# GNN layer on one core: the last two tiles' aggregation placed behind the last degrees, on the joined sum

**Profiler page.** One profiled execution on the slowest core, in us unless ns is written; L12 is line 12 of the kernel. 1 busy time (PEld: TensorE's weight loads), 2 busy tenths in 40 slices (PEclk: granted clock), 3 DMA queues, 4 the chain that ended last, 5 costly groups with the idle time before them and its releaser, 6 DMA issues.

```text
span 645.1 us, 6402 instructions
## 1 busy us (share of the span) xinstructions
PE 548.5 (85%) x2606; PEld 187.2 (29%) x2606; DVE 556.6 (86%) x332; ACT 49.5 (8%) x88; POOL 3.6 (1%) x23
## 2 busy tenths in 40 slices
PE   3699999788797986889788797887988998999897
PEld 3453332222222222222222232222322442322222
DVE  5799998968989599895998959899597999999897
ACT  5540000000000000000000000000002311000000
POOL 2000000000000000000000000000000000000000
PEclk9699999999898999989999899989999998999999
DMA  9999999999999999999999999999999999999994
GB/s 369 441 427 422 436 433 429 431 431 435 433 433 429 432 433 433 433 430 433 429 433 433 431 435 427 435 433 431 433 429 435 432 428 434 418 430 426 429 417 181
DMA packets 13404, 272.83 MB, mean 423 GB/s; under 512 B 1616, under 2 KB 1872, under 8 KB 3920
## 3 DMA queue, kind: packets, MB, share of 16 engines
q1 hardware_dynamic: 11664, 269.49, 97.4%
q10 hardware_dynamic: 1728, 3.18, 1.3%
HBM read 270.57 MB, written 2.10 MB: 423 GB/s over the span
## 4 chain that ended last, share of the span: by engine, by line
DMA 56%; PE 35%; DVE 7%; issue 1%; ACT 0%; SPq 0%; ACTq 0%; DVEq 0%
DMA ring<-adj 49%; PE agg L603 22%; PE x_tr L626 5%; DVE acc L451 4%; DMA ring<-adj_parts 4%; PE agg L614 4%; DMA w_rows<-w 3%; PE p_mm L577 1%; DVE lead L451 1%; PE x_tr L667 1%; PE deg L655 0%; PE h_tr L565 0%; PE x_tr L635 0%; DVE tmp_sb L480 0%; DVE tmp_sb L486 0%
## 5 line engine op out<-in xcount | busy, mean ns | idle before, releaser
L603 PE MATMUL agg<-ring,proj 128*64 128x512 f32 x1792 | 407.7, 609 | 61.9 <-DMA ring<-adj 60.0
L451 DVE TENSOR_TENSOR acc<-acc,ring 128x2048 f32<-128x2048 f32 x148 | 339.3, 2292 | 46.9 <-DMA ring<-adj 40.8
L603 PEld LDWEIGHTS agg<-ring,proj 128*64 128x64 f32 x1792 | 126.8, 140 | 335.9 <-issue 246.4
L451 DVE TENSOR_TENSOR lead<-lead,ring 128x2048 f32<-128x2048 f32 x46 | 105.4, 2292 | 19.4 <-DMA ring<-adj 16.4
L614 PE MATMUL agg<-ring,x_t 128*64 128x512 f32 x192 | 43.8, 598 | 2.6 <-DMA ring<-adj_parts 1.7
L337 ACT COPY agg_sb<-agg 128x512 f32<-128x512 f32 x9 | 5.3, 587 | 442.2 <-PE agg L603 399.7
L626 PE MATMUL x_tr<-ring,ones 128*32 128x512 f32 x192 | 23.5, 634 | 9.1 <-DMA ring<-adj 9.1
L614 PEld LDWEIGHTS agg<-ring,x_t 128*64 128x64 f32 x192 | 13.3, 136 | 31.6 <-issue 27.4
L451 DVE TENSOR_TENSOR lead<-ring 128x2048 f32<-128x2048 f32 x9 | 20.6, 2289 | 2.1 <-DMA ring<-adj 2.1
L451 DVE TENSOR_TENSOR acc<-lead,ring 128x2048 f32<-128x2048 f32 x9 | 20.6, 2290 | 0.5 <-issue 0.2
L614 PE MATMUL agg<-ring,proj_more 128*64 128x512 f32 x64 | 15.1, 594 | 1.1 <-DMA ring<-adj_parts 1.1
(11 more groups left out here) (90 smaller groups left out, 163.3 us busy)
## 6 DMA issues: line engine op xcount, KB each, us to landing
ring<-adj SPq DMA_DIRECT2D x56, 4096.0 KB, 29.1
ring<-adj_parts SPq DMA_DIRECT2D x12, 2048.0 KB, 26.9
ring<-adj_parts SPq DMA_DIRECT2D x6, 1024.0 KB, 28.0
out<-x_t ACTq DMA_DIRECT2D x7, 256.0 KB, 14.4
ring<-adj_parts SPq DMA_DIRECT2D x3, 512.0 KB, 28.8
proj<-x SPq DMA_DIRECT2D x2, 512.0 KB, 6.1
proj<-x ACTq DMA_DIRECT2D x2, 512.0 KB, 7.6
ring<-adj_parts SPq DMA_DIRECT2D x2, 256.0 KB, 21.6
```

The source lines that it names most:

```text
L451: nc.vector.tensor_tensor(to[:, :], so_far[:, :], piece(j), ALU.add).then_inc(pieces_added, grown)
L603: last = nc.tensor.matmul(agg[half * D:(half + 1) * D, :], proj_of((k * S + i) * TP + t), at[:, t, half, :], start=(k == i == t == 0), sto ...
```

**Timings so far.**

| what | value |
|---|---|
| time, median of 3 runs | 647.85 us (646.76 to 648.21) |
| the profiled execution: its own time | 647.05 us |
| the profiled execution: its span | 645.1 us |
| TensorE (PE) busy | 548.5 us, 85% of the span |
| VectorE (DVE) busy | 556.6 us, 86% |
| ScalarE (ACT) busy | 49.5 us, 8% |
| DMA | 272.83 MB, mean 423 GB/s |
| granted TensorE clock, mean | 0.971 |
| the chain that ended last | DMA 56%, PE 35%, DVE 7% |

**Computes.**

```python
h = jnp.maximum(_layernorm(x, axis=-1), 0.0)          # x: 8192 x 64
deg = jnp.sum(adj, axis=1, keepdims=True)             # adj: 8192 x 8192, float32 zeros and ones
nb_agg = adj @ h / jnp.maximum(deg, 1.0)
X_cat = jnp.concatenate([h, nb_agg], axis=1)
out = jax.nn.relu(X_cat @ W.T)                        # W: 64 x 128
return x + out
```

**Change tried.** The loop over `TAIL` leaves out the last two tiles; the accumulation in `agg` ends with tile 61, and `agg` is copied from there. TensorE then takes the degrees of both tiles, those of VectorE's fold, and releases `finish`. The join leaves its sum in `joined` open, and the two tiles are added onto it (`aggregate_joined`), each in two matmuls of 256 columns, the half columns going to the two halves of the partitions. The number of matmuls of `agg` falls by two, and that of `joined` rises by four.

```diff
--- before.py
+++ after.py
@@ -606,14 +606,14 @@
                                                 stop=(k == NCH - 1 and i == S - 1 and t == TP - 1))
                 return last
 
-            def aggregate_part(at, width):
+            def aggregate_part(at, width, end=RING * PIECE):
 
                 tiles = width * TL // PIECE
                 for t in range(tiles):
                     tile = at * TL // PIECE + t
                     last = nc.tensor.matmul(agg[tile % 2 * D:(tile % 2 + 1) * D, :], proj_last(tile),
                                             ring[:, at + t * C:at + (t + 1) * C],
-                                            start=(tile < 2), stop=(tile >= NT - 2))
+                                            start=(tile < 2), stop=(tile >= end * TL // PIECE - 2))
                 return last
 
             def degrees(src, first=False, final=False):
@@ -656,12 +656,23 @@
                                                 start=False, stop=True, skip_group_check=True)
                 return last
 
-            def join(n):
+            def join(n, more=False):
                 pe.wait_ge(agg_read, n + 1)
                 for half in range(2):
                     last = nc.tensor.matmul(joined[half * D:(half + 1) * D, 0:PC], pair[:, :],
-                                            agg_sb[:, half * PC:(half + 1) * PC], start=True, stop=True)
-                last.then_inc(joined_ready, 1)
+                                            agg_sb[:, half * PC:(half + 1) * PC], start=True, stop=not more)
+                return last
+
+            def aggregate_joined(at, width):
+
+                tiles = width * TL // PIECE
+                for t in range(tiles):
+                    tile = at * TL // PIECE + t
+                    for half in range(2):
+                        src = at + t * C + half * PC
+                        last = nc.tensor.matmul(joined[half * D:(half + 1) * D, 0:PC], proj_last(tile),
+                                                ring[:, src:src + PC], start=False, stop=(tile == NT - 1))
+                return last
 
             def root_term(columns, root, finishes=1):
                 nc.tensor.matmul(root[:, :], w1[:, :], h_t[:, columns], start=True,
@@ -752,23 +763,23 @@
             pe.wait_ge(agg_read, LAST + 1)
 
 
-            for i, (at, width) in enumerate(TAIL):
+
+            end = TAIL[-2][0]
+            for i, (at, width) in enumerate(TAIL[:-2]):
                 pe.wait_ge(tail_landed[i], 16)
                 for j in TAIL_DIRECT:
                     if at <= j * PIECE < at + width:
                         degrees_part(piece(j), first=(j == TAIL_DIRECT[0]))
-                if width == QUARTER:
-                    degrees_on(ring[:, at:at + width])
                 for first in HALVES_DIRECT:
                     if at <= first < at + width:
                         degrees_on(ring[:, first:first + HALF])
-                last = aggregate_part(at, width)
+                last = aggregate_part(at, width, end)
                 if i == 0:
                     pe.wait_ge(pieces_added, WHOLE + RING)
                     degrees_part(acc[:, :], final=True).then_inc(acc_read, 1)
                 if i == 1:
                     add_quarters_part(LAST).then_inc(deg_ready, 1)
-                    join(LAST)
+                    join(LAST).then_inc(joined_ready, 1)
                 if at == CLOSED * PIECE:
                     pe.wait_ge(pieces_added, WHOLE + RING + CLOSED)
                     degrees_part(acc[:, :], final=True).then_inc(acc_read, 1)
@@ -776,9 +787,13 @@
                     pe.wait_ge(finished, LAST + 2)
                     add_quarters_part(LAST + 1)
             last.then_inc(pieces_used, RING)
+            for i in (len(TAIL) - 2, len(TAIL) - 1):
+                pe.wait_ge(tail_landed[i], 16)
+                degrees_on(ring[:, TAIL[i][0]:TAIL[i][0] + TAIL[i][1]])
             pe.wait_ge(pieces_added, FOLDED)
             degrees_on(lead[:, 0:QUARTER]).then_inc(deg_ready, 1)
-            join(LAST + 1)
+            join(LAST + 1, more=True)
+            aggregate_joined(end, RING * PIECE - end).then_inc(joined_ready, 1)
 
 
 # ---- launch: one core; numpy only reorders the arrays ----
```

**Forecast.** The prediction took TensorE's stream to the last degree matmul, then VectorE's steps and the output store, as the bound. Of 0.86 us removed, about 0.8 was kept, taking 647.85 us to 647.05 us, range 646.3 to 647.9.

**Outcome.** The kernel needs nearly the same time, 0.15% less.

| | before | after |
|---|---|---|
| time, median (16 runs each) | 646.78 us | 645.96 us |
| lowest to highest | 646.61 to 648.21 us | 645.77 to 646.67 us |
| ratio | | 0.9985, 95% interval 0.9978 to 0.9992 |
| span of the profiled execution | 645.1 us | 644.0 us |

The change makes the kernel faster by 0.15% or 1.0 us by the ratio, whose interval allows 0.5 to 1.4 us, and by 0.8 us by the medians. The kernel before came out at 646.78 us over 16 runs, 1.07 us under the median of the first three.

The account below looks back on a forecast made before the run.

Parts of the forecast that it names:

- What bounds the end: End of kernel: no data waits; the chain runs through TensorE's stream, VectorE's seven steps and the store of the output.
- What is taken out: TensorE's stream ahead of the last degrees: aggregation of the last two tiles leaves, 2 x 0.43 = 0.86 us.
- The fold does not become the wait: VectorE's last fold ends at 638.37 us, before the degree matmul that reads it could start at about 638.8.
- The near tie: Before VectorE's multiplication: joined sum ready about 640.8 us, degree chain about 640.75; about 0.8 of 0.86 us kept.
- the start of the join: TensorE after the last degrees: twelve instructions of join and two tiles run from about 639.3 us, taking 1.28 us.
- The drain: End of the join on TensorE: 0.22 us of drain, shown by the join's 0.65 us for four instructions.
- That the copy of the aggregate must come early too: ScalarE's 0.59 us copy starts when tile 61 is done, near 638.0 us, and is over before the join.
- The clock as the way to be slower: Last 23 us: a dip to about 0.85 would add about 2.8 us, time near 649.9 us; slower has chance 0.07.
- the time to subtract from: Whole kernel: 647.85 us was the base from which the gain of about 0.8 us was taken.

**Why the direction was right and the time fell outside the range.**

**Main cause.** At the end of this kernel TensorE works through one ordered stream at a granted clock of 1.00 with all data landed, and VectorE's final steps wait for the last degree matmul in it (the degrees are the column sums of `adj`). The change took the aggregation of the last two tiles out from ahead of that matmul. VectorE started 0.90 us earlier, counted from the last point up to which the two programs do the same, the degree matmuls of line 635 (22.17 us after their start instead of 23.07), and the end moved by the same 0.90 us (last multiplication after 23.58 instead of 24.48 us). The measured ratio is 0.9985, interval 0.9978 to 0.9992. The time, 645.96 us, fell under the forecast range of 646.3 to 647.9 us because the gain was taken off a base 1.07 us too high: 647.85 us, where the kernel before has a median of 646.78.

**What bounds the end: right.** It was said that nothing waits for data there and that TensorE's stream sets the start of VectorE's steps. In the changed kernel, TensorE is busy for 2.30 of 2.30 us between 636.9 and 639.2 us, with no DMA traffic and a granted clock of 1.00. With the two tiles aggregated onto the joined sum but ahead of the fold's degrees, VectorE started after 23.51 us and the multiplication came 0.44 us later than in the kernel before; it is the place in the stream that counts. In that run VectorE's fold was done at 638.24 us, and the matmuls that read it began at 639.87, behind twelve other instructions of the stream. The Trainium skill, page "TensorE: Matmul & The Clock Gate", section "The mechanism" (Part 3), states that matmuls keep program order in their starts and in their ends; this trace agrees, with those 1.63 us.

**What is taken out: right, a little small.** Two tiles were priced at 0.86 us, half of the 1.72 us that four tiles take in a row. In the chain before, the rows of these two tiles, mixed with degree matmuls, sum to 0.91 us, and 0.90 us was gained.

**The fold does not become the wait: right.** VectorE adds pieces of `adj` together, so that TensorE sums only what is left; it was said that this fold would be done before TensorE came to it. It ended at 638.17 us and the matmuls that read it started at 638.42, behind others of TensorE; the 0.25 us between them is less than the 0.4 forecast. With four tiles moved instead of two it did become the wait (0.39 us).

**The near tie: right that the moved work fits, wrong on which path ends last.** The joined sum was expected 0.05 us behind the degrees, so that 0.06 us of the 0.86 would be lost. Counted from the start of line 635's matmuls, since the two traces differ there by 0.24 us, it was expected after 23.66 us. It came after 640.32 - 616.90 = 23.42 us, and the degrees' second transpose ended after 23.55; nothing was lost. The mis-sized term is the start of the join: it was put where VectorE starts (639.3 us, 22.16 after that start), but TensorE issued it at 638.86 us, 21.96 after, while the last degrees were still draining. The drain was counted twice, once ahead of the join and once behind it. The timeline of the kernel before has the start of the stretch in question:

```profile
637.80 0.60 PE L655 MATMUL deg<-ring,ones 128*64 128x256 f32 x4
```

That is 20.66 us after the start of line 635's matmuls, and twelve instructions at 0.107 us from there end at 21.94 us, which is where the join began. The chain of waits starts the same stretch at 637.97, 0.17 us later, because there a row begins only where the row ahead of it ends. With the two tiles left out altogether the multiplication came after 23.58 us, to the hundredth the time of the changed kernel. The room is small, though: with four tiles behind the degrees VectorE waited 0.85 us for the joined sum, and the median span was 0.75 us above the changed kernel's.

**That the copy of the aggregate must come early too: implied, and shown.** ScalarE's copy of `agg` was expected to start at 638.0 us and to be over before the join; it ran from 637.78 to 638.36, and the join began at 638.86. With the order of the degrees changed but both tiles still added before the copy, VectorE started as early (22.17 us) and then waited 0.89 us for the joined sum; the multiplication came after 24.43 us and the ratio was 1.0001. In the kernel before the joined sum was ready at 641.07 us, 0.55 us ahead of the multiplication, less than the 0.90 us by which the degrees came earlier; and with the two tiles, the copy and the join all behind the last degrees it came 0.38 us later still (24.31 us after the start of line 635's matmuls instead of 23.93).

**The clock as the way to be slower: did not happen.** A dip of the clock on the last 23 us was named as a danger; the granted clock stayed at 1.00 from 600 to 642 us in the changed kernel.

**The step that failed: the time to subtract from.** The prediction took 0.8 us off 647.85 us, the median of three runs, and gave 647.05 with a range from 646.3. Over 16 runs the kernel before has a median of 646.78 us; 0.8 us off that is 645.98, and 645.96 was measured. That this meets to 0.02 us is luck: the ratio's interval allows a gain of 0.5 to 1.4 us, and the 0.8 itself counted a small loss that did not come, where the traces show 0.90. Two of the first three runs, 647.85 and 648.21, lay high; the other fourteen of the 16 are at 646.61 to 646.99. That the base was uncertain could have been read beforehand: the remaining run of the three was at 646.76 and the profiled execution at 647.05, and the range should have reached as far down as those less the gain, to about 645.9. In 33 more runs of the kernel before the span stayed mostly near its median of 645.1 us, while device time minus span went from 1.75 to 2.87 us; one run of 647.77 us had a span of 644.9. A part of the scatter thus lies outside the span, and another in it (a run of 648.28 us had a span of 646.4). What causes either, and why two of the first three runs were high, is not known from these runs.

**What to carry to other kernels.**

When an engine works in order and several results leave it at the end, try to put first the one with the longest way still to go behind it, and to split the other so that its slow hand-over (here copy and join) happens before its last terms, which are then added to what was handed over. In this kernel both were needed together. Size the move by the time that the first result spends elsewhere: two tiles fitted into the 1.4 us of VectorE's four steps on the degrees, four did not. Take the start of an instruction from the timeline; in the chain of waits a row begins only where the one ahead of it ends. When a forecast is a small difference, set its range by the scatter of the base, and look at the spans beside the device times before trusting a median of three.

**What the runs showed that was not expected.**

Device time less span varied by over 1 us between runs of the same kernel (1.75 to 2.87 us over 33 runs of the kernel before), more than the whole effect of the change. The last two tiles, added in half columns onto the sum that the join left open, ran at the same pace as the earlier ones: eight instructions in 0.86 us, read in the run where the fold's degrees stood behind them. And the join of four instructions was issued 0.44 us after the first of the degree matmuls ahead of it, though each of those shows 0.38 us of its own and the first four together 0.60; the stream's pace, not the shown length of a matmul, tells when the next one starts.
